# The last stage of a five-layer kernel: two importance products and two raised copies move from VectorE to GpSimd, the cross-attention keys are packed in pairs, and the orders of the stage are laid out anew

**Profiler page.** The page is one execution under the profiler, slowest core; times in us unless marked ns, Lnnn a source line. Parts: engine busy times, 40 slices in busy tenths (PEclk is TensorE's granted clock), DMA queues, the critical chain, the costliest instruction groups (busy, mean ns, idle before and its releaser), DMA issues.

```text
span 4145.2 us, 95245 instructions
## 1 busy us (share of the span) xinstructions
PE 3731.5 (90%) x35618; PEld 2483.0 (60%) x35618; DVE 2389.2 (58%) x6957; ACT 1742.1 (42%) x4677; POOL 127.5 (3%) x234
## 2 busy tenths in 40 slices
PE   3999999999999999999977887899998899998885
PEld 1565666666666666666645565666666666666663
DVE  0334434334344343443445553788888888888887
ACT  1333434334334333343322223555555555555552
POOL 0000000000000000000000000000000000000000
PEclk9999999999999999999989998999999999999996
DMA  4100000000000000000032101000000000000000
GB/s 105 26 16 11 16 16 10 18 11 15 18 10 16 16 10 18 13 13 18 9 84 47 33 28 42 18 23 18 18 21 18 18 23 18 18 22 18 18 12 7
DMA packets 118262, 92.22 MB, mean 22 GB/s; under 512 B 35984, under 2 KB 117184, under 8 KB 117440
## 3 DMA queue, kind: packets, MB, share of 16 engines
q1 hardware_dynamic: 118208, 91.50, 8.4%
HBM read 70.47 MB, written 12.60 MB: 20 GB/s over the span
## 4 chain that ended last, share of the span: by engine, by line
issue 60%; PE 18%; DVE 14%; ACT 4%; POOL 1%; SPq 1%; DMA 1%; DVEq 0%; POOLq 0%; ACTq 0%
PE banks L1201 8%; PE banks L1193 3%; PE banks L1334 2%; ACT probs L1735 2%; DVE probs L2242 2%; DVE z L2343 2%; DVE low L2338 2%; SPq L562 1%; PE banks L1318 1%; POOL rstd L802 1%; PE banks L1428 1%; PE banks L1265 1%; DVE low_live L2348 1%; DVE low_live L2349 1%; DVE ties L2351 1%
## 5 line engine op out<-in xcount | busy, mean ns | idle before, releaser
L883 PE MATMUL banks<-cT,wkv 128*128 128x512 f32 x1024 | 511.4, 622 | 10.0 <-ACT kT L1541 4.8
L883 PE MATMUL banks<-wkv,cT 128*128 128x512 f32 x1024 | 479.8, 601 | 16.3 <-ACT v L1541 15.0
L1567 ACT ACTIVATE probs<-banks,neg_max 128x256 f32<-128x256 f32 x512 | 237.3, 470 | 402.2 <-DVE neg_max L1965 402.2
L1541 ACT ACTIVATE v<-banks 128x512 f32<-128x512 f32 x256 | 152.9, 597 | 504.4 <-PE banks L883 504.4
L1972 DVE COPY probsT<-banks 128x512 f32<-128x512 f32 x256 | 177.1, 692 | 293.6 <-PE banks L941 293.6
L1735 ACT ACTIVATE probs<-probs,neg_max 128x256 f32<-128x256 f32 x512 | 253.2, 498 | 155.7 <-DVE neg_max L2242 155.0
L883 PEld LDWEIGHTS banks<-cT,wkv 128*128 128x128 f32 x1024 | 174.4, 190 | 229.0 <-issue 195.2
L883 PEld LDWEIGHTS banks<-wkv,cT 128*128 128x128 f32 x1024 | 182.0, 190 | 183.8 <-issue 154.5
L1201 PE MATMUL banks<-ccT,wk 128*128 128x512 f32 x512 | 275.5, 666 | 3.2 <-ACT ccT L1714 3.2
L1965 DVE TENSOR_REDUCE neg_max<-banks 128x2 f32<-128x512 f32 x256 | 174.0, 690 | 151.6 <-PE banks L929 151.5
L941 PEld LDWEIGHTS banks<-ident,probs 128*128 128x128 f32 x1024 | 124.8, 141 | 154.8 <-issue 114.6
(11 more groups left out here) (296 smaller groups left out, 6947.3 us busy)
## 6 DMA issues: line engine op xcount, KB each, us to landing
c_in<-in_ctx SPq DMA_DIRECT2D x32, 512.0 KB, 3.9
cc_in<-in_ctx SPq DMA_DIRECT2D x32, 512.0 KB, 3.8
f<-in_L_ffn_f SPq DMA_DIRECT2D x8, 1024.0 KB, 10.6
x_in<-in_x SPq DMA_DIRECT2D x32, 128.0 KB, 2.0
v<-v SPq DMA_DIRECT2D x64, 64.0 KB, 2.0
x_after_a<-x_out SPq DMA_DIRECT2D x32, 128.0 KB, 1.7
xb_in<-x_after_a SPq DMA_DIRECT2D x32, 128.0 KB, 2.0
xnbT<-x_after_a SPq DMA_DIRECT2D x32, 128.0 KB, 2.1
```

What stands on the lines that cost most here:

```text
L883: last = pe.matmul(bank[:, cols], lhs(h), rhs(h), start=h == 0, stop=h == DH - 1)
L1541: act.activation(dst, src, ACT.Copy, **how).then_inc(fill_moved.sem, 1)
L1567: last = act.activation(probs[:, i % 2, hh, :], s_ps[:, i % 2, hh, :], ACT.Exp, bias=neg_max[:, n:n + 1], accum_out=row_sum[:, n:n + 1])
```

**Timings so far.**

- median of 3 runs: 4142.75 us
- profiled execution, its own time: 4147.04 us
- its span: 4145.2 us
- granted TensorE clock, mean: 0.956
- TensorE busy (matmul): 3731.5 us, 90%
- VectorE busy: 2389.2 us, 58%
- ScalarE busy: 1742.1 us, 42%
- GpSimd busy: 127.5 us, 3%

**Computes.**

```python
x = x + L0_xattn(layernorm(x), ctx)     # stage a
x = x + L0_attn(layernorm(x))           # stage a
x = x + L0_ffn(layernorm(x))            # stage b
x = x + L1_xattn(layernorm(x), ctx)     # stage c, "cross"
x = x + L1_attn(layernorm(x))           # stage c, "head" and "own"
x = x + L1_ffn(layernorm(x))            # stage c, end of "own"

# L1_xattn: 16 heads of 16 columns
scores = einsum('bhtd,bhsd->bhts', x @ wq, ctx @ wk) + bias      # 64 queries x 256 keys
out = (softmax(scores) @ (ctx @ wv)) @ wo

# L1_attn: 16 heads, 4 index heads, causal
w = sigmoid(x @ W_Iw)
match_gate = sigmoid(einsum('bthd,bshd->bhts', q_I, k_I) + gate_bias)
imp = w[..., None] * match_gate * sigmoid(head_bias)
imp_masked = where(causal, imp, 0)
k_t = clip(floor(128 * var(imp_masked) / avg_V), 32, 256)
sel = top k_t keys of every query by imp (the first 4 always)
scores = rotary(q) @ rotary(k).T / 4, where sel and causal, else -1e30
out = (softmax(scores) @ (v * sigmoid(x @ W_gv))) * sigmoid(x @ W_go) @ W_o
# L1_ffn
out = (x @ CB.T) * (SCB / 127) + bias
```

**Modification.**

- The products of the gate with the weight and with the causal mask, and the copies `z` and `z_barred`, run on GpSimd. The factor 2**64, which the copies applied, sits in the causal mask now; the square of the deviation scales it away. The copies subtract a broadcast table and `match` instead of a fused multiply and subtract.
- The weight `wk2` puts two head groups into the 32 rows of a tile (group t even in rows 0 to 15, group t odd in rows 16 to 31), and the queries of a group keep zeros in the other half. The keys are two tiles instead of four, with two fills and two evictions instead of four. The score products keep their number and shapes.
- The steps of the stage on TensorE, ScalarE, VectorE and GpSimd, and the PSUM slots of the fills, stand in another order.
- Some set-up semaphores are merged.

```diff
@@ -52,28 +52,27 @@
 
 
 C_FILLS = (
-    ("x", "x", "fifth"), ("q", "x", "right"), ("normal", "head", "fifth"), ("c1", "x", "left"),
-    ("cross_scores0", "cross_scores", "scores"), ("v0", "x", "right"), ("v1", "x", "fifth"), ("cross_scores1", "cross_scores", "scores"),
-    ("index", "head", "fifth"), ("c0", "x", "left"), ("p0", "x", "right"), ("match", "match", "scores"),
-    ("k0", "x", "fifth"), ("p1", "x", "right"), ("value_gate", "head", "left"), ("cross_scores2", "cross_scores", "scores"),
-    ("p3", "x", "right"), ("p2", "x", "fifth"), ("cross_outputs0", "cross_outputs", "fourth"), ("qk", "head_dve", "left"),
-    ("e1", "tail", "fifth"), ("cross_scores3", "cross_scores", "scores"), ("e0", "tail", "right"), ("cross_outputs1", "cross_outputs", "fourth"),
-    ("p4", "x", "fifth"), ("own_outputs", "outputs", "scores"), ("p5", "x", "right"), ("p6", "x", "left"),
-    ("p7", "x", "fifth"), ("own_rows", "tail", "right"), ("cross_outputs2", "cross_outputs", "fourth"), ("pads0", "head", "left"),
-    ("own_projection", "tail_dve", "right"), ("cross_outputs3", "cross_outputs", "fourth"), ("values", "head_dve", "left"), ("out_gate", "head", "fifth"),
-    ("o", "x", "right"), ("x4", "tail", "left"), ("projection", "result", "fourth"), ("linear", "tail_dve", "left"),
-    ("k3", "x", "fifth"), ("pads1", "head", "right"), ("k2", "x", "left"), ("scores", "scores", "scores"),
-    ("k1", "x", "right"),
+    ("x", "x", "left"), ("v0", "x", "fifth"), ("q", "x", "right"), ("cross_scores0", "cross_scores", "scores"),
+    ("v1", "x", "fifth"), ("normal", "head", "fourth"), ("c0", "x", "left"), ("index", "head", "right"),
+    ("value_gate", "head", "left"), ("cross_scores1", "cross_scores", "scores"), ("c1", "x", "right"), ("k0", "x", "right"),
+    ("p0", "x", "fifth"), ("match", "match", "scores"), ("p1", "x", "fifth"), ("p2", "x", "left"),
+    ("cross_scores2", "cross_scores", "scores"), ("p3", "x", "fifth"), ("k1", "x", "right"), ("qk", "head_dve", "fifth"),
+    ("cross_outputs0", "cross_outputs", "fourth"), ("cross_scores3", "cross_scores", "scores"), ("p5", "x", "left"), ("cross_outputs1", "cross_outputs", "fourth"),
+    ("p4", "x", "left"), ("e1", "tail", "right"), ("e0", "tail", "left"), ("values", "head_dve", "fifth"),
+    ("pads0", "head", "right"), ("own_outputs", "outputs", "scores"), ("cross_outputs2", "cross_outputs", "fourth"), ("own_rows", "tail", "right"),
+    ("p6", "x", "left"), ("p7", "x", "fifth"), ("own_projection", "tail_dve", "right"), ("cross_outputs3", "cross_outputs", "fourth"),
+    ("out_gate", "head", "left"), ("o", "x", "fifth"), ("pads1", "head", "right"), ("x4", "tail", "left"),
+    ("projection", "result", "fourth"), ("linear", "tail_dve", "fifth"), ("scores", "scores", "scores"),
 )
 C_ACT_MOVES = (
-    "x", "q", "normal", "v1", "v0", "c1", "index", "c0", "p0", "k0",
-    "p1", "value_gate", "p2", "p3", "e1", "e0", "p4", "p5", "p7", "p6",
-    "own_rows", "pads0", "out_gate", "o", "x4", "k3", "pads1", "k2", "k1",
+    "x", "q", "v0", "normal", "c0", "v1", "index", "value_gate", "c1", "k0",
+    "p0", "p1", "p2", "p3", "k1", "p5", "p4", "e1", "e0", "pads0",
+    "own_rows", "p6", "p7", "out_gate", "o", "x4", "pads1",
 )
 C_DVE_MOVES = (
-    "qk", "own_projection", "values", "linear",
+    "qk", "values", "own_projection", "linear",
 )
-C_START = ("c0", "c1", "k0", "k1", "k2", "k3")
+C_START = ("c0", "c1", "k0", "k1")
 C_GROUP = {name: group for name, group, _ in C_FILLS}
 C_SLOT = {name: slot for name, _, slot in C_FILLS}
 PARTS = {"x": "cross", "cross_scores": "cross", "cross_outputs": "cross", "result": "cross", "head": "head", "head_dve": "head", "match": "head", "scores": "head",
...
         ccT = C("ccT", [DH, CT * P])
-        k2T = C("k2T", [T, CT * P])
+        k2T = C("k2T", [T // 2, CT * P])
         v2 = C("v2", [CT, D])
...
@@ -625,9 +624,10 @@
             load_a_context(1)
             load_a_x(1)
             for h in range(DH):
-                for pad, w in ((wq2, L1x["wq"]), (wk2, L1x["wk"])):
-                    load_c(pad[:, h].rearrange("p t j c -> p (t j) c")[:, :, 0:HD],
-                           halves(w)[:, h, :].rearrange("p (n c) -> p n c", c=HD))
+                for t in range(T):
+                    tile_of = lambda w: halves(w)[:, h, t * J * HD:(t + 1) * J * HD].rearrange("p (j c) -> p j c", c=HD)
+                    load_c(wq2[:, h, t, :, HD * (t % 2):HD * (t % 2 + 1)], tile_of(L1x["wq"]))
+                    load_c(wk2[:, h, t // 2, :, t % 2, :], tile_of(L1x["wk"]))
             for dst, src in ((wv2, L1x["wv"]), (wo2, L1x["wo"]), (w_iw, L1a["W_Iw"]), (wv3, L1a["W_v"]), (wgv3, L1a["W_gv"]),
                              (wgo3, L1a["W_go"]), (wo3, L1a["W_o"])):
                 load_c(dst[:, :, :], halves(src))
@@ -791,10 +791,9 @@
 
             pool.memset(wqk_pad[:, :, :, :, :, :], 0.0)
             pool.memset(void_k[:, :, :, :], 0.0).then_inc(a_pads_zeroed, 1)
-            pool.memset(wq2[:, :, :, :, :], 0.0)
-            pool.memset(wk2[:, :, :, :, :], 0.0).then_inc(a_pads_zeroed, 1)
-            pool.memset(neg_half[:, :], -0.5).then_inc(zeros_set, 1)
-            pool.wait_ge(zeros_set, 1)
+            pool.memset(wq2[:, :, :, :, :], 0.0).then_inc(a_pads_zeroed, 1)
+            pool.memset(neg_half[:, :], -0.5).then_inc(a_pads_zeroed, 1)
+            pool.wait_ge(a_pads_zeroed, 3)
 
             def cross_a(r):
                 for k in range(2):
...
@@ -828,6 +827,21 @@
                 pool.wait_ge(var3_ready.sem, var3_ready.at(r, 1))
                 pool.tensor_tensor(rstd3[:, :], var_eps3[:, :], neg_half[:, :], ALU.pow).then_inc(rstd3_ready.sem, 1)
 
+            def match_c(m):
+
+                pool.wait_ge(h_step.sem, h_step.at(m, MATCH_WEIGHT_STEPS))
+                pool.tensor_tensor(match, match, bc(weight, 2, SQ), ALU.mult).then_inc(match_scaled.sem, 1)
+                pool.wait_ge(match_scaled.sem, match_scaled.at(m, 1))
+                pool.tensor_tensor(match, match, bc(causal[:, :], 1, IH), ALU.mult).then_inc(match_scaled.sem, 1)
+
+            def raised_c(r, m, own):
+
+                pool.wait_ge(match_scaled.sem, match_scaled.at(m, 2))
+                if own:
+                    pool.wait_ge(c_step.sem, c_step.at(r, ABOVE_STEPS))
+                for dst, start in ((z, excluded), (z_barred, barred)):
+                    pool.tensor_tensor(dst[:, :, :], bc(start[:, :], 1, IH), match[:, :, ::-1], ALU.subtract).then_inc(z_ready.sem, 1)
+
             def tail_c(r):
                 pool.wait_ge(c_var_ready.sem, c_var_ready.at(r, 1))
                 pool.tensor_tensor(c_rstd[:, :], c_var_eps[:, :], neg_half[:, :], ALU.pow).then_inc(c_rstd_ready.sem, 1)
@@ -835,10 +849,14 @@
             def round_c(r, now, before):
                 if "head" in now:
                     head_c(r + 1)
+                if "ahead" in now:
+                    cross_c(r + 3)
                 if "own" in now:
                     tail_c(r)
-                if "ahead" in now:
-                    cross_c(r + 3)
+                if "head" in now:
+                    match_c(r + 1)
+                if "head" in now:
+                    raised_c(r, r + 1, "own" in now)
 
             cross_c(0)
             round_c(-2, FIRST, ())
@@ -1269,12 +1287,12 @@
                 def context(h):
 
                     fill(f"c{h}", context_of(n + 1, h))
-                    if h == 0:
+                    if h == 1:
                         pe.wait_ge(x_made.sem, x_made.at(n, place(C_ORDER, f"c{h}", now)))
                         pe.nop().then_inc(c_ctx_used.sem, 1)
 
                 def key_products(t):
-                    return products([(lambda h: wk2[:, h, t].rearrange("p j c -> p (j c)"),
+                    return products([(lambda h: wk2[:, h, t].rearrange("p j s c -> p (j s c)"),
                                       lambda h: ccT[:, h, :], slice(0, CT * P))])
 
                 def keys(t):
@@ -1311,12 +1329,12 @@
 
                 def scores(t):
 
-                    ready(f"cross_scores{t}", ("q", (x_moved, n, 0, 0) if start else moved(f"k{t}", FULL, 1)))
+                    ready(f"cross_scores{t}", ("q", (x_moved, n, 0, 0) if start else moved(f"k{t // 2}", FULL, 1)))
                     for b in range(BPR):
                         for j in range(J):
                             rows = slice(HS * j, HS * (j + 1))
                             last = pe.matmul(s2_ps[b * SQ:(b + 1) * SQ, j, :], q2T[rows, t, b * SQ:(b + 1) * SQ],
-                                             k2T[rows, t, b * SK:(b + 1) * SK], start=True, stop=True)
+                                             k2T[rows, t // 2, b * SK:(b + 1) * SK], start=True, stop=True)
                     last.then_inc(s2_made.sem, 1)
                     last_in[C_SLOT[f"cross_scores{t}"]] = moved(f"cross_scores{t}")
 
...
@@ -1433,83 +1451,74 @@
                     first_context_and_keys()
                 if "cross" in now:
                     normal_x()
```

(205 more changed lines are left out.)

11 lines of the change are left out of this document (3 added, 8 removed).

**After the run.** The kernel now needs 1.7% less time.

The kernel after takes 4070.4 us (median of 6 runs, 4070.05 to 4073.41) against 4141.9 us before in the same runs: ratio 0.983, 95% interval 0.9819 to 0.9841. The forecast was 4075 us.

A forecast was written before the change was run, and what follows sets the result against it. The prediction took TensorE and VectorE, both close to the bound in the last stage, as limiting in turn. Terms of 1.7 and 0.5 made 2.2 us a round, 68 us over some 31 rounds: 4143 to 4075 us, range 4025 to 4120.

The forecast's parts named there:

- VectorE's 1.7 us a round from the move to GpSimd: Last stage, VectorE's chain: two products and two raised copies of about 0.425 us leave it, counted whole, 1.7 us a round.
- 0.5 us a round from the freed idle time and the orders: Last stage: freed TensorE time and new orders shorten VectorE's idle 6 us a round by an estimated 0.5 us.
- TensorE's key products: End of TensorE's order, beside VectorE's chain: four key fills become two, 4.4 us a round go, mostly only relieving TensorE.
- A TensorE that idles more may be granted less clock: TensorE in the last stage: more idling may lower its granted clock; no size given, chance of slower overall 0.08.
- The strongest way to the other side: Slow GpSimd: VectorE waits for both pairs, over 3 us a round against 2.2 saved, about 4180 us; chance of slower 0.08.

**Why the prediction was right, and where its sum was not.**

**The outcome.** The kernel got 72 us faster (4141.9 to 4070.4 us, ratio 0.983), and the forecast of 4075 us held. The cause it gave was mostly another, and that the number came so close is luck: two of its terms were off in opposite directions. The main cause is the new orders of the steps: with the four operations put back on VectorE and the key products computed twice, so that the orders (and two evictions a round) are what is left, the kernel took 4093.3 us, 49 us under the kernel before. The evictions are not it: with the packed keys alone, which drop the same two, the rounds of the kernel before stayed at 47.79 us. VectorE does the same work in both, 41.8 and 42.0 us a round, and idles 3.7 instead of 5.9 us of it.

**VectorE's 1.7 us a round from the move to GpSimd: the term was too large.** The prediction counted four operations of 0.425 us whole. In the new orders the move is worth 24 us, not 53: with the four put back on VectorE alone the kernel took 4094.0 us against 4070.4. By the round, with the key products doubled on both sides, it is 45.70 against 44.78 us, 0.9 us. Part of what leaves comes back. The operations took 0.61, 0.73, 0.72 and 0.91 us on GpSimd, and three VectorE operations that run beside them lengthened: the tail's normalised rows from 0.41 to 0.69, the deviation from 0.43 to 0.69, the cross rows from 0.40 to 0.81 us, together 0.95 us. Where the four stayed on VectorE in the same orders these took 0.41, 0.43 and 0.41 us, so that it is the neighbour and not the order. VectorE also waits 0.69 us for the second product in most rounds. That the price is not higher is because another wait, 0.7 us a round for the last layer's result (6.0 us in 400), went.

The GPSIMD Engine Reference of the Trainium skill (section 1, Specifications) says that GpSimd shares its SBUF interfaces with VectorE, and that VectorE instructions with two SBUF inputs or in a two-port mode contend with it. The deviation, with two SBUF tensors, agrees (0.43 to 0.69 us); the two normalised rows have one SBUF tensor and two pointer scalars, and lengthened at least as much. Which mode they run in no row says; alone they took 0.41 us, like a two-tensor operation (0.42 us) and not like the `TENSOR_SCALAR` without pointers of the same size (0.29 us), so a two-port mode is not what the times suggest, and the page does not say whether pointer scalars count as inputs. The same page (section 3.1) gives GpSimd 1.96 times VectorE's time for a two-input operation of 2048 elements; here, with 256, it was 1.4 to 2.1 times (0.61 to 0.91 against 0.425 us).

**0.5 us a round from the freed idle time and the orders, called a guess: the term was too small, and it is the main one.** It measured 2.1 us a round (47.79 to 45.70). The two errors, 0.8 us too much and 1.6 us too little, stood against each other; with 0.5 us given back to the clock (below) a round got 2.5 us shorter where 2.2 were forecast. The prediction had in its own rows that VectorE idled 13% of a round, 6 us, and that TensorE's clock was 0.91, and did not ask what VectorE waited for or what the clock cost. The waits were 1.1 us a round for ScalarE's exponential, 0.9 for cross scores, 0.8 and 0.7 for the two residual results.

**How the orders pay: mostly by TensorE's clock.** The rounds of the kernel before are not alike. Two of them, with the same instructions (us, then busy time of PE, PEld, DVE, ACT and POOL, then the granted clock):

```profile
2913.46:2959.43 45.97, 40.75 (x493) 28.45 (x492) 41.98 (x148) 26.22 (x76) 1.64 (x3) 1.00 0.07 20
3007.26:3055.08 47.82, 43.39 (x493) 30.52 (x492) 42.07 (x148) 26.22 (x76) 1.64 (x4) 0.93 0.07 19
```

The second is the usual one. In it VectorE waits for the exponential and for the cross scores; in the first, at full clock, it waits for neither, and of other engines only for the two residual results (0.8 and 0.6 us), as in the second too:

```profile
DVE m L2382 <- ACT e L1805: 1.3, 1, 1.3
DVE carrier L2240 <- PE banks L1318: 0.6, 1, 0.6
```

In both TensorE stands 1.90 us for ScalarE's eviction of the values. Behind that the clock is 0.50 for some 7 us in the usual round (from near 3029 us) and stays at 1.00 in the other, and the same eight products take 1.83 or 1.16 us (the round at full clock first):

```profile
2935.04 1.16 PE L1201 MATMUL banks<-cxnT,w_index 128*128 128x128 f32 x8 [1.90 <-ACT v L1708]
3028.84 1.83 PE L1201 MATMUL banks<-cxnT,w_index 128*128 128x128 f32 x8 [1.90 <-ACT v L1708]
```

TensorE's transposes come late, and so do ScalarE's evictions, which stand ahead of the exponential in its list. At full clock ScalarE has them done and stands 1.17 us for VectorE's input; in the usual round the input ends at 3039.28 us, and ScalarE gets to the exponential 1.7 us later:

```profile
2945.51 1.06 ACT L1805 ACTIVATE e<-e 128x1024 f32<-128x1024 f32 x1 [1.17 <-DVE e L2378]
3040.96 1.06 ACT L1805 ACTIVATE e<-e 128x1024 f32<-128x1024 f32 x1
```

Of the 28 full rounds five run at full clock (46.0 us), 17 at 0.93 (47.8 us) and six at 0.90 (49.5 us); each of the five at full clock follows one at 0.90. With the new orders alone the longest single stand of TensorE in 3000 to 3400 us is 1.1 us, the rounds are at 1.00 or 0.96, and those at full clock take mostly 45.5 us. Why the clock falls in one round of the old lists and not in another, though the stand of 1.90 us is in both, the runs do not show. An estimate from these rounds: 0.5 us of the 2.1 is what the orders give at full clock (45.98 to 45.52), and 1.6 us is the cost of the half-clock stretches that the new orders mostly avoid (1.8 us a round before, 0.2 with them). No run held the clock of the old lists at 1.00 throughout, so this split is not shown by an experiment of its own.

A high clock alone is not enough. In the new lists VectorE does the rotary products and the fourth biased scores between giving the exponential its input and asking for its sums, and TensorE makes those scores ahead of the exponential's transposes. With this one step of VectorE put back behind the input the kernel took 4162.1 us instead of 4093.3, at a granted clock of 0.99. VectorE's waits rose by 2.0 us a round, 1.3 for the exponential and 0.9 for attention outputs that a held PSUM bank had made late, and the round by 2.1 us.

**The lists pay only as a set.** VectorE's new list on the other engines' old ones took 4269 us at best (median 4347), and the others' new lists under VectorE's old one took 4469 us. Moving only the sums, the step that is worth 69 us in the new lists, made the old kernel 4% slower (4312.9 us): VectorE then waited some 4 us a round for scores that TensorE's list has behind other products and the exponential's transposes, and most of the loss is in rounds where TensorE's granted clock fell to 0.81 to 0.90. Which of the remaining moves pay, and how much, was not taken apart.

**TensorE's key products: right, no gain to count, but as a balance of two effects.** The prediction put their 4.4 us a round off the path. With all of that work put back the kernel took 4068.0 us against 4070.4 with it gone, and with the packed keys alone the kernel before went from 4142.0 to 4138.1 us, its full rounds unchanged at 47.79 us. At full clock a round of the kernel after takes 44.6 us with either amount of key products, so TensorE's work there is covered by VectorE's chain. Ahead of the first tail, in the partial rounds, the halved products save 6 us (in the profiled executions the tail's row statistics first start at 2674.8 instead of 2681.0 us; with the four operations on VectorE it is 13 us), and the lower clock takes as much or more back in the rounds.

**"A TensorE that idles more may be granted less clock": it happened, at a small price.** Busy time by window in a round of the kernel after (the number after POOL is the granted clock):

```profile
3010.30:3012.30 2.00, 0.99 (x21) 0.60 (x19) 1.97 (x6) 1.40 (x6) 0.00 (x0) 1.00 0.56 197
3012.30:3014.30 2.00, 0.31 (x2) 0.31 (x3) 1.90 (x4) 1.64 (x6) 0.00 (x0) 0.98 0.00 0
3014.30:3016.30 2.00, 2.00 (x24) 1.43 (x22) 1.87 (x4) 1.06 (x2) 0.00 (x0) 0.50 0.00 0
...
3032.30:3034.30 2.00, 2.00 (x10) 1.82 (x9) 1.14 (x1) 1.20 (x3) 0.00 (x0) 0.50 0.29 66
```

TensorE is busy 1.3 of 4 us (it stands 2.7 us for an eviction), and the clock falls to 0.50, the 1.2 GHz level, when work comes back; it falls again near 3032, and VectorE then waits 1.71 us for a residual result. This round takes 46.3 us; one at full clock takes 44.6. With the key products doubled TensorE stands 1.1 us at most, the clock of this window is 1.00, and nearly every round took 44.6 us. So the halved key products give back about 0.5 us a round (44.78 against 45.28, or 0.4 us in the mean of all 28). From the first start of the tail's row statistics to the last, 31 rounds, it is 1386.3 against 1376.9 us, 9 us, of which the earlier start makes up 6. With the four operations on VectorE the halved products cost the rounds 13 us in the same way, at a clock of 0.94 against 0.98. TensorE: Matmul & The Clock Gate of the Trainium skill (HAM oscillation — how this bites in real kernels) describes such a fall after idle stretches inside a loop; the trace agrees.

**The strongest way to the other side** had GpSimd at 1.5 us for an operation and VectorE waiting for both pairs. The operations took 0.6 to 0.9 us, and only the first pair is waited for. (Its 4180 us needs 3.4 us of waits a round; 3 us would give some 4168.)

**What to carry to other kernels.**

Where several engines run fixed lists against each other, read what the fullest engine waits for before its work is counted, and read it round by round: here the two longest of four waits, 2 us together, were there only in the rounds in which TensorE's clock had halved, and a 4.4 us block of TensorE work was worth almost nothing. An engine off the critical path still matters when its clock halves: here that alone made a round of the kernel before 1.85 us longer. A step that waits is covered only if what is put before it comes from the other engines in time, so lists have to be moved together, and a single move can cost 4% that is worth 1.7% in company. An operation that goes to GpSimd takes part of its time back from VectorE's neighbours.

**What the hardware showed that was not expected.**

- The same list of the same instructions takes 45.97 us in a round at full clock and 47.82 us in one with some 7 us at half clock, and only in the second does VectorE wait for ScalarE's exponential (1.3 us), though ScalarE's own work takes 26.22 us in both.
- More TensorE work made the loop faster: 16 us more of it in 400 (359.6 against 343.2), with the granted clock at 1.00 instead of 0.94, took a mean round from 45.28 to 44.78 us. The whole kernel was 2.4 us apart, 4068.0 and 4070.4 us, and the two ratio intervals (0.9802 to 0.9835 and 0.9819 to 0.9841) overlap, so for the whole it is no slower rather than faster.
- A normalising operation with one SBUF tensor and two pointer scalars went from 0.41 to 0.81 us beside a GpSimd operation on two tensors, while a reduction of one tensor kept its 0.42 us though a GpSimd operation started within it.
